# Variances and a weight difference on GpSimd, two tiles added on VectorE, and context differences at other places, in a two-layer Perceiver kernel

**Trace summary.** One profiled execution on the slowest core, in us unless ns is written; L12 is line 12 of the kernel. 1 busy time (PEld: TensorE's weight loads), 2 busy tenths in 40 slices (PEclk: granted clock), 3 DMA queues, 4 the chain that ended last, 5 costly groups with the idle time before them and its releaser, 6 DMA issues.

```text
span 630.4 us, 9339 instructions
## 1 busy us (share of the span) xinstructions
PE 612.9 (97%) x3112; PEld 463.0 (73%) x3112; DVE 462.9 (73%) x877; ACT 328.3 (52%) x757; POOL 391.1 (62%) x276
## 2 busy tenths in 40 slices
PE   8998998999999999999999999999999999999998
PEld 6666566768667586675866568888756779999997
DVE  5699888989889888899888964676796775333333
ACT  3665834908439075281660533465346754565552
POOL 2867799798768767687675720454142423877772
PEclk9999999999999999999999999999999999999999
DMA  8900000001000006000330007040092101545400
GB/s 299 334 1 1 0 2 1 1 0 31 4 1 2 1 2 267 0 1 1 135 150 2 1 1 317 2 200 1 1 367 117 47 17 59 199 146 192 151 16 17
DMA packets 12521, 48.62 MB, mean 77 GB/s; under 512 B 1856, under 2 KB 2240, under 8 KB 11200
## 3 DMA queue, kind: packets, MB, share of 16 engines
q1 hardware_dynamic: 12192, 47.58, 20.2%
q10 hardware_dynamic: 288, 0.53, 0.3%
HBM read 47.84 MB, written 0.26 MB: 76 GB/s over the span
## 4 chain that ended last, share of the span: by engine, by line
PE 73%; DVE 10%; POOL 8%; issue 4%; ACT 4%; DMA 1%; SPq 0%; DVEq 0%; POOLq 0%; ACTq 0%
PE ps L1793 11%; PE ps L2070 7%; PE ps L2072 7%; PE ps L2071 7%; POOL psums L512 6%; PE ps L1781 3%; PE ps L1782 3%; PE ps L1780 3%; PE ps L2265 2%; PE ps L2063 2%; PE ps L1697 2%; PE ps L1971 2%; PE ps L1763 2%; PE ps L1738 2%; PE ps L1737 2%
## 5 line engine op out<-in xcount | busy, mean ns | idle before, releaser
L512 POOL TENSOR_TENSOR psums<-psums,S 128x512 f32<-128x512 f32 x108 | 142.6, 1320 | 14.6 <-POOL psums L512 0.4
L1793 PE MATMUL ps<-S,V 128*128 128x512 f32 x256 | 129.0, 592 | 0.3 <-ACT S L716 0.3
L1091 DVE SCALAR_TENSOR_TENSOR S<-ps,krstd,maskT 128x512 f32<-128x512 f32 x128 | 95.4, 747 | 25.5 <-PE ps L1782 23.7
L1780 PE MATMUL ps<-QH,KH 128*128 128x512 f32 x128 | 91.9, 718 | 1.0 <-DVE S L1091 1.0
L1117 DVE TENSOR_TENSOR S<-S,ps 128x512 f32<-128x512 f32 x128 | 79.1, 676 | 9.3 <-PE ps L1806 9.3
L716 ACT ACTIVATE S<-S 128x512 f32<-128x512 f32 x128 | 73.1, 635 | 7.0 <-DVE S L1117 7.0
L603 POOL TENSOR_TENSOR guL<-gu,guH 128x1408 fp32r<-128x1408 f32 x16 | 51.4, 3212 | 39.7 <-ACT guH L888 39.7
L1081 DVE TENSOR_TENSOR ps<-ps,S 128x512 f32<-128x512 f32 x104 | 71.5, 687 | 0.0
L1599 DVE SCALAR_TENSOR_TENSOR h<-ps,comb,sg 128x176 f32<-128x176 f32 x64 | 22.7, 396 | 60.1 <-ACT sg L904 60.1
L496 POOL TENSOR_TENSOR KL<-K,KH 128x512 fp32r<-128x512 f32 x32 | 41.9, 1310 | 28.3 <-ACT K L653 20.8
L1793 PEld LDWEIGHTS ps<-S,V 128*128 128x128 f32 x256 | 46.4, 189 | 14.6 <-issue 5.0
(11 more groups left out here) (279 smaller groups left out, 1623.5 us busy)
## 6 DMA issues: line engine op xcount, KB each, us to landing
gu<-in_gu SPq DMA_DIRECT2D x16, 704.0 KB, 5.0
dn<-in_down SPq DMA_DIRECT2D x12, 384.0 KB, 3.1
ctxF<-in_ctxT SPq DMA_DIRECT2D x8, 512.0 KB, 10.8
wo<-in_wo SPq DMA_DIRECT2D x2, 2048.0 KB, 9.7
w<-in_w SPq DMA_DIRECT2D x1, 2560.0 KB, 8.5
d<-in_d SPq DMA_DIRECT2D x1, 2304.0 KB, 15.0
wq<-in_wq SPq DMA_DIRECT2D x4, 512.0 KB, 12.0
wsw<-in_wsw SPq DMA_DIRECT2D x1, 2048.0 KB, 7.3
```

What stands on the lines that cost most here:

```text
L512: nc.gpsimd.tensor_tensor(psums[n % 2][:], S[:, 0, :] if j == 1 else psums[n % 2][:], S[:, j, :], ALU.add).then_inc(psum_step, 1)
L1091: nc.vector.scalar_tensor_tensor(out=S[:, j, :].rearrange("p (h q) -> p h q", h=GH), in0=SC[j % 3][:].rearrange("p (h q) -> p h q", h=GH), ...
L1780: mm(SC[j % 3][:], KH[:, keys], QH[:], start=True, stop=False)
L1793: last = mm(PO[:], V[n // 2 % 2][:, j, n % 2, :], S[:, j, :], start=(j == 0), stop=(j == NT - 1))
```

**Starting point.**

| | before |
|---|---|
| median of the runs | 633.16 us |
| time of the profiled execution | 632.21 us |
| its span in the profile | 630.4 us |
| TensorE busy (PE) | 612.9 us, 97% |
| VectorE busy (DVE) | 462.9 us, 73% |
| GpSimd busy (POOL) | 391.1 us, 62% |
| ScalarE busy (ACT) | 328.3 us, 52% |
| granted TensorE clock | 1.00 throughout |

**Reference program.**

```python
q = (layernorm(x) @ Wq + bq)          # 16 heads of 128
k = (ctx @ Wk + bk); v = ctx @ Wv + bv  # 4 heads of 128, repeated over 4 query heads each
q = q * rsqrt(mean(q * q) + 1e-6) * qn_w
k = k * rsqrt(mean(k * k) + 1e-6) * kn_w
scores = (q @ k.T) / sqrt(128) + mask
out = softmax(scores) @ v
x = x + out @ Wo
```

**Change tried.** The variances of the queries and keys are formed on GpSimd, right ahead of the power. The low part of the first weights is formed on GpSimd behind the first group's sums instead of on VectorE between score tiles. VectorE adds the tiles 14 and 15 of the first group into M, and GpSimd adds M to its sum behind tile 10. GpSimd's first addition and its second come between the differences of the next group's keys; in every group the fourth key difference moves behind the first seven additions. Three of VectorE's 16 subtractions of the first group move behind the first scores of the second. The fourth context difference of one batch moves behind the last query; the four of the other batch, two behind each of the first two groups' sums, go to the two groups after the first, one between the key differences and one behind the sums of each. Some waits and the order of a few small operations follow from this. Unchanged lines are left out:

```diff
+PAIR_BEHIND = 10
...
 def squared(n, t):
...
+def summed(n, j):
+    if n or j <= PAIR_BEHIND:
+        return max(j, 1)
+    return min(j + 1, NT - 3) if j < NT - 3 else NT - 1
 def column(e):
...
             def query_scale(u):
+                pool.wait_ge(q_squared, u + 1)
+                nc.gpsimd.tensor_scalar(qvar[:, u, :], qss[:, u, :], 1.0 / P, 1e-6, ALU.mult, ALU.add).then_inc(q_var, 1)
...
             def key_norms(n, i):
+                if early(n, 2 * i + 1):
+                    pool.wait_ge(k_reduced, reduced(n, 2 * i + 1))
+                else:
+                    pool.wait_ge(k_squared, squared(n, 2 * i + 1))
+                cols_ = slice(i * NT // 2, (i + 1) * NT // 2)
+                nc.gpsimd.tensor_scalar(kvar[:, n % 2, cols_], kss[:, n % 2, cols_], 1.0 / P, 1e-6,
+                                        ALU.mult, ALU.add).then_inc(kvar_ready, 1)
...
-                cols_ = slice(i * NT // 2, (i + 1) * NT // 2)
...
-            def sum_probs(n, tiles):
+            def sum_probs(n, tiles, paired=0):
                 for j in tiles:
...
-                        pool.wait_ge(psum_step, n * (NT - 1) + j - 1)
+                        pool.wait_ge(psum_step, n * (NT - 1) + j - 1 + paired)
...
-                                            S[:, j, :], ALU.add).then_inc(psum_step, 1)
+                                            S[:, j, :], ALU.add).then_inc(psum_step, 2 if paired and j == NT - 3 else 1)
+            def add_pair():
+                pool.wait_ge(last_sum, 1)
+                pool.wait_ge(psum_step, PAIR_BEHIND)
+                nc.gpsimd.tensor_tensor(psums[0][:], psums[0][:], M[:], ALU.add).then_inc(psum_step, 1)
             def context_low(b, t):
...
-            def half(n, splits=lambda: None):
+            def first_weights_low():
+                pool.wait_ge(wkv_high, 1)
+                nc.gpsimd.tensor_tensor(wkvL[:, :, 0:KD * 2 * P], wkvF[:, :, 0:KD * 2 * P], wkvH[:].bitcast(F32),
+                                        ALU.subtract).then_inc(wkv_low, 1)
+            def half(n, between=lambda: None, behind=lambda: None):
...
-                    for t in range(NC):
-                        key_low(n + 2, t)
+                    key_low(n + 2, 0)
+                    key_low(n + 2, 1)
+                    between()
+                    key_low(n + 2, 2)
+                    sum_probs(n + 1, range(2, 3 if n < 0 else 2))
...
-                sum_probs(n + 1, range(1, NT // 2))
+                sum_probs(n + 1, range(3 if n < 0 else 1, NT // 2))
...
+                    key_low(n + 2, 3)
...
-                sum_probs(n + 1, range(NT // 2, NT))
-                splits()
+                if n < 0:
+                    sum_probs(0, range(NT // 2, PAIR_BEHIND + 1))
+                    add_pair()
+                    sum_probs(0, range(PAIR_BEHIND + 1, NT - 2), paired=1)
+                else:
+                    sum_probs(n + 1, range(NT // 2, NT))
+                behind()
...
+            key_low(0, 1)
...
-            key_low(0, 1)
...
+            query_low(0)
...
-            query_low(0)
...
             for u in range(1, NG):
...
-                if 2 <= u < 2 + NC:
+                if 2 <= u < 1 + NC:
...
-            half(-1, lambda: (context_low(0, 0), context_low(0, 1)))
-            half(0, splits=lambda: (context_low(0, 2), context_low(0, 3)))
-            half(1)
+            context_low(1, NC - 1)
+            half(-1, lambda: sum_probs(0, range(1, 2)), first_weights_low)
+            for n in range(2):
+                half(n, lambda: context_low(0, 2 * n), lambda: context_low(0, 2 * n + 1))
             for n in range(2, NG - 2):
...
             def query_squares(u):
...
+                if u:
+                    act.wait_ge(q_squared, u)
                 for h in range(GH):
...
+                    exps(n + 1, range(0, 2 if n < 0 else 0))
...
-                    exps(n + 1, range(0, 2 if n < 0 else 0))
+                    exps(n + 1, range(2, 3 if n < 0 else 2))
...
-                after = (0, 0, 2, 3, 4) if n >= 0 else (2, 2, 2, 3, 4)
+                after = (0, 0, 2, 3, 4) if n >= 0 else (3, 3, 3, 3, 4)
                 for i in range(NV // 2):
...
-            def query_var(u):
-                dve.wait_ge(q_squared, u + 1)
-                nc.vector.tensor_scalar(qvar[:, u, :], qss[:, u, :], 1.0 / P, 1e-6, ALU.mult, ALU.add).then_inc(q_var, 1)
             def key_sums(n, t):
...
-            def key_vars(n, i):
-                if early(n, 2 * i + 1):
-                    dve.wait_ge(k_reduced, reduced(n, 2 * i + 1))
-                else:
-                    dve.wait_ge(k_squared, squared(n, 2 * i + 1))
-                lo, hi = i * NT // 2, (i + 1) * NT // 2
-                nc.vector.tensor_scalar(kvar[:, n % 2, lo:hi], kss[:, n % 2, lo:hi], 1.0 / P, 1e-6,
-                                        ALU.mult, ALU.add).then_inc(kvar_ready, 1)
             def running_max(n, j):
...
+                elif n == 1:
+                    dve.wait_ge(sub_done, NT)
+                if n == 1 and j == NT - 1:
+                    dve.wait_ge(psum_step, PAIR_BEHIND + 1)
...
-                    dve.wait_ge(psum_step, (n - 1) * (NT - 1) + max(j, 1))
+                    dve.wait_ge(psum_step, (n - 1) * (NT - 1) + summed(n - 1, j))
...
-                    if n >= 0 and j == 5:
-                        key_vars(n + 1, 1)
...
-                    key_vars(n + 2, 0)
...
-                    subtract_maxima(n + 1, range(7, NT))
+                    subtract_maxima(n + 1, range(7, NT if n >= 0 else NT - 3))
             def context_sum(b, k):
...
+            key_sums(0, 0)
+            key_sums(0, 1)
...
-            query_var(0)
+            key_sums(0, 2)
...
-            key_sums(0, 0)
-            key_sums(0, 1)
-            key_vars(0, 0)
-            key_sums(0, 2)
...
-            key_vars(0, 1)
...
-                elif j % 2 == 0 and j // 2 + 1 < NG:
-                    query_var(j // 2 + 1)
...
             def weights_low(n):
                 def between(j):
-                    if n in (0, 2) and j == 11:
-                        dve.wait_ge(wkv_high, n // 2 + 1)
+                    if n == 0 and j == 8:
+                        dve.wait_ge(exp_done, NT)
+                        nc.vector.tensor_tensor(M[:], S[:, NT - 2, :], S[:, NT - 1, :], ALU.add).then_inc(last_sum, 1)
+                    if n == 0 and j < 2:
+                        subtract_maxima(n, range(NT - 3 + j, NT - 2 + 2 * j))
+                    if n == 2 and j == 11:
+                        dve.wait_ge(wkv_high, 2)
...
-                        pe.wait_ge(last_sum, 1)
+                        pe.wait_ge(last_sum, 2)
```

**Predicted.** TensorE bounds 15 to 140 us except for 5.7 us of waits, the ceiling. Queries 1.4, sums 2.2 and scores 1.0, less 1.2 for weights, give 3.4 us: 629.8 us, range 628.0 to 632.0.

**Effect.** The edit saved 0.65% of the run time.

| | before | after |
|---|---|---|
| median of the runs | 633.09 us (632.22 to 633.21, 4 runs) | 628.62 us (628.48 to 628.72, 4 runs) |
| ratio, 95% interval | | 0.9935 [0.9923, 0.9948] |
| time of the profiled execution | 632.21 us | 628.66 us |
| its span | 630.4 us | 626.9 us |

The account below looks back on a forecast made before the run.

Parts of the forecast that it names:

- The sums and the scores: First group: sums end near 94.6 us, so nearly all of TensorE's 2.2 us wait goes; the 1.0 us scores wait goes too.
- 1.2 us given back for the weights: Weights' low part, 2.4 us on GpSimd, starts after the last sum; TensorE needs it about 1.2 us later: 1.2 us off.
- 1.4 us from the queries: Queries' stage: with variances on GpSimd and the fourth context difference behind the last query, TensorE leaves 1.4 us earlier.
- The moved context differences: Behind the first groups' sums: the moved context differences fit into GpSimd's slack; no time was given to them.
- The strongest way to the other side: GpSimd ends its sums no earlier, TensorE waits 2.4 us more for weights than it saves: 635 us; slower given 0.06.
- the 0.4 us that the prediction estimated: Queries' stage: a variance moved to GpSimd adds 0.4 us to the about 4.6 us it already spends on each such query.

**Why the prediction was right in its sum and wrong in three of its steps.**

The prediction was 629.8 us, 3.4 us faster; the medians moved by 4.47 us to 628.62, and two executions at full clock by 3.55. The main cause is the first group's sums. With that part alone undone (all 15 additions on GpSimd behind the key differences, all subtractions ahead of the scores, the weights' low part on VectorE) the kernel took 632.36 us, and 3.74 us of the gain were lost; its two executions at full clock, 631.45 and 631.68 us, still lost 2.9. Of the pieces only the weights were tried apart (0.63 us, below); how the rest divides between VectorE's pair, the earlier start and the three subtractions is open.

That the sum came so near is in part luck: the queries gave 1.0 us less than was added up, a group behind the stretch that the prediction looked at gave 0.65 us that stood in no term, and the stretch of the first group's sums 0.3 us more than its terms.

- **The sums and the scores: right.** The prediction let the 2.2 us wait for the last sum go nearly whole, with the sums ending near 94.6 us when TensorE arrives, and the 1.0 us wait for the scores go too. The sums end at 95.30, TensorE arrives at 95.44, and neither wait is left. From TensorE's transposes of the first group's maxima to those of the second 2.28 us are gone, where the terms (2.2 + 1.0 - 1.2) made 2.0. The prediction understated what depends on it: with the old sums in the changed kernel TensorE waits 2.9 us for the last sum and 0.8 for the scores.
- **1.2 us given back for the weights: wrong step.** The weights' low part is now formed on GpSimd behind the sums, and the prediction took off 1.2 us because TensorE would wait for it. The wait is there, 1.11 us, but by the trace it is not what sets the time. The next thing TensorE needs is VectorE's maximum, and that ends at 100.05 us, when TensorE is at its transposes at 100.11. With the weights alone back on VectorE the wait for them vanished, a wait of 1.2 us for the maximum came in its place, and the kernel took 629.25 us, 0.63 more. Moving the weights to GpSimd was a gain, not a price.
- **1.4 us from the queries: only 0.4.** The prediction read the 1.3 us variances on VectorE as the block there; with them on GpSimd and the fourth context difference behind the last query, TensorE was to leave the stage 1.4 us earlier. The step that failed took the opening of the stage as unchanged. There VectorE's reordered context reductions now fall on GpSimd's small operations (3.04 us for a power of 1.01), and the second query is turned (transposed) 2.02 us later. With the reductions back ahead of the key sums the first group's transposes came at 63.05 us, 1.46 earlier than before the change, and the kernel took 628.14 us. Behind the opening the gain did come: from the second query to the eighth TensorE took 24.08 us instead of 26.46. But the variances are worth nothing on balance. With them alone back on VectorE the kernel took 628.77 us, the same within its runs: the second query came 1.36 us earlier, and the 25.43 us from there to the eighth used that up. How the shorter way divides between the variances and the fourth context difference was not isolated.
- **The moved context differences were not neutral: wrong step.** The prediction said that they fit into GpSimd's slack and gave them no time. GpSimd has the slack, but with them back at their old places the kernel took 629.17 us, 0.55 more. Its trace shows why: one VectorE instruction, the second weights' low part, took 2.19 us instead of 1.22 beside GpSimd's additions and put off a maximum, for which TensorE waited 0.64 us.
- **Not foreseen: the clock.** In the runs of the kernel before that were taken with the experiments, 14 of 27 executions had a mean granted clock of 0.997 instead of 1.0, 633.2 against 632.2 us; after the change none of four had. Filling the wait for the last sum with eight spare matmuls took the low clock away. With the old sums in the changed kernel the clock was 0.50 behind a wait of 2.88 us, and that cost 1.0 us by its trace (1.47 behind the wait, 0.43 of it given back by the next group). This is the likely home of the 0.9 us by which the medians moved more than the traces, but the times with the filling (632.54 us against 632.95) do not settle its size.

The strongest way to the other side, sums ending no earlier and the weights 2.4 us behind them, did not come: the sums end 4.0 us earlier.

**What to carry to other kernels.**

A wait in a row is worth only what the next wait behind it leaves (here nothing, by the trace, of 1.11 us for the weights): ask which operand comes last at the next place that needs several, and take the smaller of the two. When small operations are moved between VectorE and GpSimd, look at what long operation of the other engine runs at that moment: here the order of VectorE's reductions moved the second query by 1.84 us, and the move of the variances was worth nothing on balance. A wait that lets TensorE stand can cost a second time behind it, by the clock (0.50 behind a wait of 2.88 us).

**What the runs showed of the hardware.**

In these traces GpSimd and VectorE hold each other up until the other's instruction is over. A GpSimd power that takes 1.01 us elsewhere started at 32.60, just behind a VectorE reduction over two SBUF tiles (32.49 to 34.77), and ended at 35.64 us; in the other direction a VectorE variance of 0.17 us took 1.30 us in the kernel before, until GpSimd's 2.37 us difference ended. VectorE's maxima and subtractions with one operand in PSUM stay at 0.6 to 0.7 us beside GpSimd's additions, while its addition of two SBUF tiles took 1.57 us. The Trainium skill's page "SBUF — State Buffer", section "Who interferes with whom", calls it an exclusive lock on a shared pair of ports; the 3.04 and 1.30 us agree with it.

On GpSimd a multiply and add over 128 x 4 or 128 x 8 takes 0.20 us, half of the 0.4 us that the prediction estimated without naming a row for it, while the power behind it takes 1.01 and 1.64 us.
